# Relative-bias attention layer: row sums from the exponentials, probabilities scaled by GpSimd ahead of the transposes

## What was changed

The exponentials also write their row sums into `total` (`accum_out`). VectorE inverts these 8 numbers per row and unit, GpSimd multiplies the unit's 1,024 probabilities by the inverses in place, and the transposes wait for that. The products with `ones_own` are gone, and what VectorE did as reciprocal and product after the values is a copy. The transposes and the copies of the transposed blocks come one unit later in their engines' orders, `values` is issued in odd units, and its results alternate between two parts of `p_pv`. The key spreading runs three sequences ahead, in between the scalings.

```diff
--- before.py
+++ after.py
@@ -159,13 +159,13 @@
         k_t = L.sbuf("k_t", [D, 2, GROUP * T])
         c_t = L.sbuf("c_t", [D, GROUP * T])
         v_own = L.sbuf("v_own", [T, 2, GROUP * OWN])
-        ones_own = L.sbuf("ones_own", [T, 4, QUAD])
         spread = L.sbuf("spread", [D, 4, 4, T])
         bias = L.sbuf("bias", [T, HEADS, T])
         probs = L.sbuf("probs", [T, 4, HALF, T])
         probs_t = L.sbuf("probs_t", [T, 4, HALF, T])
         minus_top = L.sbuf("minus_top", [T, 4, HALF])
-        rec = L.sbuf("rec", [D, T])
+        total = L.sbuf("total", [T, 4, HALF])
+        rec = L.sbuf("rec", [T, 4, HALF])
         heads_t = L.sbuf("heads_t", [D, 2, GROUP * T])
         update = L.sbuf("update", [T, GROUP, D])
         p_score = [L.psum(f"p_score{n}", [T, 2, 4, T]) for n in range(2)]
@@ -188,6 +188,8 @@
         taken = L.sem("taken")
         topped = L.sem("topped")
         expd = L.sem("expd")
+        inverted = L.sem("inverted")
+        scaled = L.sem("scaled")
         turned = L.sem("turned")
         turned_out = L.sem("turned_out")
         weighed = L.sem("weighed")
@@ -260,7 +262,7 @@
                     last.then_inc(scored, 1)
 
                 def transposes(g):
-                    pe.wait_ge(expd, g + 1)
+                    pe.wait_ge(scaled, g + 1)
                     for bank in range(2):
                         if g >= 1:
                             pe.wait_ge(turned_out, 2 * g + bank - 1)
@@ -278,13 +280,8 @@
                     for r in range(4):
                         for k in range(4):
                             window = u * OWN + 4 * QUAD * r + QUAD * k
-                            nc.tensor.matmul(p_pv[QUAD * k:QUAD * (k + 1), 0, :], v_own[:, j % 2, window:window + QUAD],
+                            last = nc.tensor.matmul(p_pv[QUAD * k:QUAD * (k + 1), s % 2, :], v_own[:, j % 2, window:window + QUAD],
                                              probs_t[:, 2 * (s % 2) + r // 2, 4 * (r % 2) + k, :], start=(r == 0), stop=(r == 3))
-                    for r in range(4):
-                        for k in range(4):
-                            last = nc.tensor.matmul(p_pv[QUAD * k:QUAD * (k + 1), 1, :], ones_own[:, r, :],
-                                                    probs_t[:, 2 * (s % 2) + r // 2, 4 * (r % 2) + k, :],
-                                                    start=(r == 0), stop=(r == 3))
                     last.then_inc(weighed, 1)
 
                 flip(0)
@@ -304,8 +301,9 @@
                     i, n = divmod(g, UNITS)
                     if g + 2 < UNITS16:
                         scores(g + 2)
-                    transposes(g)
-                    if g % 2 == 0 and s >= 1:
+                    if g >= 1:
+                        transposes(g - 1)
+                    if g % 2 == 1 and s >= 1:
                         values(s - 1)
                     if i + 1 < NG:
                         if n == TURN_H:
@@ -324,6 +322,7 @@
                         else:
                             pe.wait_ge(added, i - 1)
                         project(i - 1)
+                transposes(UNITS16 - 1)
                 values(NB - 1)
                 pe.wait_ge(added, NG - 1)
                 project(NG - 1)
@@ -348,7 +347,8 @@
                     act.wait_ge(topped, g + 1)
                     for k in range(HALF):
                         last = nc.scalar.activation(probs[:, g % 4, k, :], probs[:, g % 4, k, :], ACT.Exp,
-                                                    bias=minus_top[:, g % 4, k:k + 1])
+                                                    bias=minus_top[:, g % 4, k:k + 1],
+                                                    accum_out=total[:, g % 4, k:k + 1])
                     last.then_inc(expd, 1)
 
                 def copy_turned(g):
@@ -364,9 +364,9 @@
                 copy_keys(0)
                 for g in range(UNITS16):
                     i, n = divmod(g, UNITS)
+                    if g >= 2:
+                        copy_turned(g - 2)
                     exponent(g)
-                    if g >= 1:
-                        copy_turned(g - 1)
                     if i + 1 < NG:
                         if n == TURN_H + 1:
                             copy_h(i + 1)
@@ -374,6 +374,7 @@
                             copy_queries(i + 1)
                         if n == KEYS + 1:
                             copy_keys(i + 1)
+                copy_turned(UNITS16 - 2)
                 copy_turned(UNITS16 - 1)
 
             @block.vector
@@ -410,12 +411,14 @@
                     nc.vector.tensor_reduce(minus_top[:, g % 4, :], probs[:, g % 4, :, :], AX.X, ALU.max, negate=True)\
                         .then_inc(topped, 1)
 
-                def divide(s):
+                def invert(g):
+                    dve.wait_ge(expd, g + 1)
+                    nc.vector.reciprocal(rec[:, g % 4, :], total[:, g % 4, :]).then_inc(inverted, 1)
+
+                def copy_heads(s):
                     j, u = divmod(s, GROUP)
                     dve.wait_ge(weighed, s + 1)
-                    order.then(nc.vector.reciprocal(rec[:, :], p_pv[:, 1, :]))
-                    nc.vector.tensor_tensor(heads_t[:, j % 2, u * T:(u + 1) * T], p_pv[:, 0, :], rec[:, :], ALU.mult)\
-                        .then_inc(divided, 1)
+                    nc.vector.tensor_copy(heads_t[:, j % 2, u * T:(u + 1) * T], p_pv[:, s % 2, :]).then_inc(divided, 1)
 
                 def add_output(j):
                     dve.wait_ge(out_done, j + 1)
@@ -426,12 +429,8 @@
                     nc.vector.tensor_tensor(xs, xs, update[:, :, :], ALU.add).then_inc(added, 1)
 
                 norm_stats(0)
-                nc.vector.memset(ones_own[:, :, :], 0.0)
                 norm_apply(0)
                 nc.vector.memset(v_own[:, :, :], 0.0).then_inc(setup, 1)
-                dve.wait_ge(setup, 1)
-                for r in range(4):
-                    nc.vector.memset(ones_own[:, r, HD * r:HD * (r + 1)], 1.0)
                 for n in range(4):
                     dve.wait_ge(flipped, n + 1)
                     last = nc.vector.tensor_copy(bias[:, 4 * n:4 * n + 4, :], p_score[n // 2][:, n % 2, :, :])
@@ -444,8 +443,10 @@
                     i, n = divmod(g, UNITS)
                     add_bias(g)
                     find_top(g)
+                    if g >= 1:
+                        invert(g - 1)
                     if g % 2 == 1 and g >= 5:
-                        divide((g - 5) // 2)
+                        copy_heads((g - 5) // 2)
                     if n == 0 and i + 1 < NG:
                         norm_apply(i + 1)
                     if n == 1 and i >= 2:
@@ -455,9 +456,10 @@
                         norm_stats(i + 2)
                     if n == UNITS - 1 and i + 1 < NG:
                         copy_values(i + 1)
+                invert(UNITS16 - 1)
                 add_output(NG - 2)
-                divide(NB - 2)
-                divide(NB - 1)
+                copy_heads(NB - 2)
+                copy_heads(NB - 1)
                 add_output(NG - 1)
 
             @block.gpsimd
@@ -476,11 +478,21 @@
 
                 norm_scale(0)
                 norm_scale(1)
-                for s in range(NB):
-                    j, u = divmod(s, GROUP)
+                def scale_probs(g):
+                    pool.wait_ge(inverted, g + 1)
+                    nc.gpsimd.tensor_tensor(probs[:, g % 4, :, :], probs[:, g % 4, :, :],
+                                            bcast(rec[:, g % 4, :], [T, HALF, T], 2), ALU.mult).then_inc(scaled, 1)
+
+                for s in range(3):
                     spread_keys(s)
-                    if u == 0 and 1 <= j and j + 1 < NG:
-                        norm_scale(j + 1)
+                for g in range(UNITS16):
+                    s, half = divmod(g, 2)
+                    i, n = divmod(g, UNITS)
+                    if n == UNITS - 2 and i + 2 < NG:
+                        norm_scale(i + 2)
+                    scale_probs(g)
+                    if half == 0 and s + 3 < NB:
+                        spread_keys(s + 3)
 
 
 def attention16_turned_pair(nc, name, x, const, w, at, ctx_t):
```

## The program it belongs to

```python
q, k, v = _split_heads(query @ wq.T), _split_heads(key @ wk.T), _split_heads(value @ wv.T)
bias = rel_table[rel].transpose(2, 0, 1)[None]
scores = jnp.einsum('bhqd,bhkd->bhqk', q, k) / math.sqrt(DK)
scores = scores + bias
attn = jax.nn.softmax(scores, axis=-1)
out = jnp.einsum('bhqk,bhkd->bhqd', attn, v)
out = out.transpose(0, 2, 1, 3).reshape(b, s, E)
return out @ fc_w.T + fc_b
```

## The kernel as it stood

| | before |
|---|---|
| time, median of 3 | 2850.15 us |
| profiled execution, own time | 2850.53 us |
| profiled execution, span | 2848.7 us |
| TensorE matmul busy, whole span | 2384.6 us |
| VectorE busy | 1887.8 us |
| ScalarE busy | 1525.3 us |
| GpSimd busy | 465.5 us |
| first exponential of the layer starts | 1855.92 us |
| last exponentials of the layer start | 2103.79 us |

### Its profile

The page is one execution under the profiler, slowest core; times in us unless marked ns, Lnnn a source line. Parts: engine busy times, 40 slices in busy tenths (PEclk is TensorE's granted clock), DMA queues, the critical chain, the costliest instruction groups (busy, mean ns, idle before and its releaser), DMA issues. The chain is left out here.

```text
span 2848.7 us, 50254 instructions
## 1 busy us (share of the span) xinstructions
PE 2384.6 (84%) x19246; PEld 1414.3 (50%) x19274; DVE 1887.8 (66%) x3904; ACT 1525.3 (54%) x3149; POOL 465.5 (16%) x438
## 2 busy tenths in 40 slices
PE   6888869999999979999969999698978996466565
PEld 3555546666644433346644444355554653344443
DVE  7899845666677655667744554488873225988883
ACT  5766737777732224445534344288952332566664
POOL 2334331111100011222200000011114004001100
PEclk9999979999999989999969999889988997688887
DMA  2000010000010001011110000200021111000000
GB/s 67 2 2 2 2 41 5 9 5 9 1 42 1 1 14 53 16 26 37 37 22 0 1 1 1 85 21 9 9 61 34 34 35 50 1 12 30 16 30 12
DMA packets 47840, 59.37 MB, mean 21 GB/s; under 512 B 10667, under 2 KB 33268, under 8 KB 46580
## 3 DMA queue, kind: packets, MB, share of 16 engines
q1 hardware_dynamic: 45556, 51.95, 6.0%
q0 software_dynamic: 2048, 4.20, 0.5%
HBM read 39.61 MB, written 9.18 MB: 17 GB/s over the span
## 5 line engine op out<-in xcount | busy, mean ns | idle before, releaser
L130 POOL TENSOR_TENSOR l_rstd<-l_moments,const_minus_half 128x4 f32<-128x4 f32 x88 | 106.2, 1207 | 1120.4 <-DVE l_moments L124 1115.4
L3297 DVE SCALAR_TENSOR_TENSOR l_mix<-l_decay,l_cb 128x1024 f32<-128x1024 f32 x128 | 172.3, 1357 | 39.0 <-ACT l_decay L3175 38.0
L3175 ACT ACTIVATE l_decay<-l_p_ring 128x1024 f32<-128x1024 f32 x128 | 129.7, 1022 | 100.7 <-PE l_p_ring L3049 99.4
L883 DVE TENSOR_REDUCE l_top<-l_ring 128x8 f32<-128x1024 f32 x128 | 150.7, 1219 | 48.7 <-PE l_ring L695 48.7
L350 ACT ACTIVATE l_probs<-l_probs,l_minus_top 128x128 f32<-128x128 f32 x512 | 156.8, 393 | 33.6 <-DVE l_minus_top L410 33.6
L2328 DVE TENSOR_TENSOR l_hidden<-l_act_out,l_p_spread 128x512 f32<-128x512 f32 x128 | 85.7, 683 | 103.9 <-ACT l_act_out L2164 103.4
L1279 DVE TENSOR_REDUCE l_minus_top<-l_p_score 128x4 f32<-128x1024 f32 x64 | 78.3, 1224 | 109.2 <-PE l_p_score L1099 104.1
L1990 PE MATMUL l_p_out<-l_hidden,w_wd 128*128 128x512 f32 x256 | 134.9, 610 | 13.0 <-DVE l_hidden L2328 11.9
L2164 ACT ACTIVATE l_act_out<-l_p_gate,w_eb 128x512 f32<-128x512 f32 x128 | 86.4, 686 | 104.8 <-PE l_p_gate L1972 104.3
L1972 PE MATMUL l_p_gate<-l_h_t,w_wg 128*128 128x512 f32 x256 | 136.8, 618 | 0.2 <-issue 0.2
L4011 DVE TENSOR_TENSOR l_srt<-l_srt 128x1024 f32<-128x1024 f32 (+3 forms) x112 | 115.1, 1027 | 11.9 <-ACT l_srt L3868 10.0
(11 more groups left out here) (558 smaller groups left out, 6153.7 us busy)
## 6 DMA issues: line engine op xcount, KB each, us to landing
l_c_t<-in_ctx_t SPq DMA_DIRECT2D x24, 256.0 KB, 2.8
l_q_rows<-l_q_t SPq DMA_DIRECT2D x64, 64.0 KB
l_rows_in<-l_zero SPq DMA_DIRECT2D x1, 2432.0 KB
l_tile_h<-l_rows_in SPq DMA_DIRECT2D x38, 64.0 KB, 1.9
l_rows_out<-l_tile_y SPq DMA_DIRECT2D x38, 64.0 KB, 1.5
w_mask<-in_mask SPq DMA_DIRECT2D x1, 2048.0 KB, 8.5
l_k_rows<-l_k_t SPq DMA_DIRECT2D x32, 64.0 KB
w_wg<-in_l2f_wg SPq DMA_DIRECT2D x1, 2048.0 KB
```

Of the source, the lines that this page charges most:

```text
L130: return nc.gpsimd.tensor_tensor(rstd[:, :], moments[:, :, 1], minus_half[:, 0:moments.shape[1]], ALU.pow)
L883: nc.vector.tensor_reduce(top[:, b % 2, half * HALF:(half + 1) * HALF, 0], s, AX.X, ALU.max)\
L3175: nc.scalar.activation(decay[:, g % RING, :, :], p_ring[slot % 2][:, :, :], ACT.Exp).then_inc(evicted, 1)
L3297: nc.vector.scalar_tensor_tensor(mix[:, g % RING, :, :], decay[:, g % RING, :, :], 1.0, bcast(cb[:, i % 2, n // 4, :], [T, QH, T], 1), ALU ...
```

## Timing with the edit

Run time went up by 2.3%.

The changed kernel takes 2916.21 us (median of 4, 2911.44 to 2920.71) against 2850.35 us beside it: ratio 1.0226, 95% interval 1.0206 to 1.0247. It is 66 us slower; the forecast was 2874 us with a range up to 2898.

The account below looks back on a forecast made before the run. ScalarE was taken to bound the changed layer, with 253 to 271 us of work. The sum was 2850 + 12 to 30 - 2 (drain), likeliest 2874 us, range 2857 to 2898.

Parts of the forecast that it names:

- only the one layer changes: Whole kernel: only the relative-bias layer changes, its stretch between first and last exponential going from 249.7 to 262 to 280 us.
- The reads: ScalarE, relative-bias layer: an accumulator read after each of 512 exponentials adds about 30 us if partly hidden, 48 if not.
- the rival in which the reads cost ScalarE almost nothing: ScalarE, relative-bias layer: reads nearly free, gaps go, kernel ends near 2832 us; chance of faster 0.07.
- the waits for the maxima would be given back: ScalarE, relative-bias layer: exponentials wait mostly for the maxima; gaps of 26.9 us shrink to about 9 as VectorE is lighter.
- should shrink to about 9 us: ScalarE's gaps between first and last exponential of the layer: from 26.9 to about 9 us, since VectorE is lighter.
- the copies now lag by two units: Between exponential and transpose: the lag covers a reciprocal, the GpSimd product and the first transposes, about 3.2 us.
- the product of 1,024 columns: GpSimd, relative-bias layer: 64 products of about 2.1 us each; with spreading 2.6 us a unit, under ScalarE's 4.2.
- The rival in which VectorE makes it take twice as long: GpSimd product disturbed by VectorE: GpSimd sets 4.8 us a unit, kernel ends near 2905 us; no separate chance given.
- The drain: After the last exponential: loses a sum product and a wide reciprocal, gains the GpSimd product; about -2 us.
- TensorE and VectorE come down well below ScalarE: Relative-bias layer: TensorE loses 33.6 us of sum products, VectorE 28.4 of wide reciprocals, gaining some 0.3 a unit at most.

## Looking back

### Why the prediction was wrong

The main cause of the 66 us are two costs that the change puts on ScalarE, which is the busiest engine of the changed layer: a read of the accumulator behind each of 512 exponentials, and a wait of 4.2 us in seven of the eight groups of four sequences, because GpSimd's key spreading now stands in front of a scaling and waits for ScalarE's next exponentials. With both taken out (exponentials without row sums, and the keys spread two sequences ahead instead of three) the kernel took 2853.5 us, against 2916.2 changed and 2850.3 before.

The prediction said that only the one layer changes and that ScalarE would bound it. That held: the stretch from first to last exponential grew by 67.0 us, and ScalarE is the busiest engine there with 271.6 us.

The reads were named, and sized at 30 to 48 us of ScalarE. They came out at the top of that: the distance from one exponential to the next grew from 0.30 to 0.39 us, some 47 us for 512, and ScalarE's busy time in the stretch by 48.8 us. With the spreading two sequences ahead, taking the reads out saved 39.8 us; added alone to the kernel before they made 44.9 us of work and cost 20.2 us, since gaps, nearly all of them waits for the maxima, took up 24.6. So the rival in which the reads cost ScalarE almost nothing fell. That the waits for the maxima would be given back was right: in the changed layer they fell from 33.6 to 12.6 us.

The step that failed was that ScalarE's gaps "should shrink to about 9 us". They grew from 26.9 to 45.1 us. The prediction gave the reason why the longer way from exponential to transpose would not add to them: "the copies now lag by two units, which covers a reciprocal, the product and the first transposes (about 3.2 us)". For a unit that GpSimd takes at once that is right; the trace has steady units in which ScalarE doesn't wait at all. It counted GpSimd's time per unit, and left out the order of its instructions. The program has the key spreading three sequences ahead, and its first sequence of each group needs keys that ScalarE copies only after the exponentials of the fifth unit of the group before. The scaling of the fourth unit stands behind it. The chain is then 5.8 us longer, more than the lag covers, and ScalarE stands for 4.2 us, seven times. With the spreading two sequences ahead, which changes three lines, these waits were gone and the kernel took 2893.3 us: 22.9 us less. That is inside the range that was given, though near its top.

The rest of the gaps, 23.5 us with the spreading two sequences ahead, was not foreseen either. TensorE is late for the transposes. In part it waits for the GpSimd product, in part it is held at the output projection for VectorE's copy of the values, which now stands behind the small reciprocals (10.0 us in the changed layer, nothing before), and in part it runs at the lower clock. Its granted clock in the stretch went from 0.96 to 0.81 once it waited more and had the sum products taken away. With the spreading two sequences ahead, putting these products back took the clock from 0.80 to 0.90 and gave 2885.5 us; cutting the GpSimd product to 4 columns gave 2882.7 us. The intervals of both overlap that of 2893.3 us, though the four times with the small product (2879.1 to 2884.7) all lie below the four without the cut (2887.4 to 2897.2). How the 23.5 us divide is open.

GpSimd was sized about right: the product of 1,024 columns took 1.90 us where 2.1 were forecast. The rival in which VectorE makes it take twice as long did not come: all 64 took 1.89 to 1.90 us. It is VectorE that was held. The drain, from the end of the last exponential to the last addition to the residual, took 9.8 us against 10.8: 1 us gained instead of 2.

The prediction also had TensorE and VectorE come down well below ScalarE, by 33.6 us of sum products and 28.4 us of wide reciprocals. They are below it, TensorE only because ScalarE rose, but neither came down by what was removed. VectorE's busy time in the stretch went from 212.1 to 209.9 us, as small reciprocals, copies and the holds by GpSimd took the place of what was removed. TensorE's went up, from 226.8 to 242.7 us, at the lower clock. What the layer gained in waits for the maxima it lost in waits for the transposes: with ScalarE's two costs taken out, the first were 18.5 us less than before and the second 28.5 us more, and the kernel is still 3 us behind the one before.

### What to carry to other kernels

A row sum from an exponential is not free: here it added 0.09 us to each of 512 on one of three engines that were almost equally full (227, 223 and 212 us), and the two that it was to relieve ended with 243 and 210 us. Price an accumulator output by the distance between starts in rows where one is used. When work on the critical chain is given to an engine that was only running ahead, go through that engine's program order instruction by instruction, and ask of each one what it waits for. A wait that cost nothing while nobody stood behind it becomes part of the chain: here a lead of three sequences cost 22.9 us more than one of two. Do the same for every engine that gets a new wait, as VectorE did with the small reciprocals: whatever follows in its order is late with it.

### What the runs showed of the hardware

While GpSimd's product runs, some instructions of VectorE don't finish before it has. This is the timeline of the changed kernel around one product, at 1977 us:

```profile
1977.46 2.66 DVE L136 TENSOR_SCALAR l_h<-x_res,l_moments,l_rstd 128x128 f32<-128x128 f32 x4
...
1977.63 1.90 POOL L483 TENSOR_TENSOR l_probs<-l_probs,l_rec 128x1024 f32<-128x1024 f32 x1 [1.15 <-DVE l_rec L416]
```

The four take 1.10 us in a stretch without the product; here they end at 1980.12, 0.59 us after it. In the mean the norm's scaling of 128 columns from SBUF to SBUF took 670 ns against 340 before, and the addition to the residual, with two inputs in SBUF, 1761 against 692. The bias addition from PSUM (1203 ns against 1218) and the maximum (1220 in both) did not change, and neither did the GpSimd product. The Trainium skill, in SBUF — State Buffer, section "SBUF: two separate sides", says that VectorE's operations in a two-port mode or with two SBUF inputs and GpSimd's share a pair of ports as an exclusive lock, held for the whole instruction. The trace agrees for VectorE; that GpSimd is held in its turn does not show in it, as its product took 1.89 to 1.90 us all 64 times. With the product cut to 4 columns, on top of the spreading two sequences ahead, VectorE's busy time in the layer fell from 209.9 to 193.7 us. What these 16 us cost the kernel is not shown apart: the waits for the maxima were only 2.3 us beyond the first, but TensorE waits for VectorE too.

The GpSimd product was cheaper per element than other products of the program. With an operand that is one number per head, repeated over 128 columns, it took 1.90 us for 1,024 elements, and the key spreading 1.04 us for 512; a product in the first layer whose operands both change from element to element took 1.26 us for 512 at the least, and 2.25 at the median. That the repeated operand is the reason is not shown.
